# A gated cross-attention block on one core: context in natural order, full-array value products, statistics of a quad one result at a time

## The chip, the cores and the metric

One core of one Trainium2 chip runs the whole kernel. The metric is the device time in microseconds (us) of one execution, lower is better. The engines named below are PE (TensorE, matrix products), DVE (VectorE), ACT (ScalarE), POOL (GpSimd) and SP (SyncE, which here only issues DMAs). Each works through its own list of instructions in order and waits for the others by semaphores.

## The reference

There are 32 items of 64 channels x 512 positions (x) and 32 contexts of 64 x 128 (ctx), all fp32. The 512x512 FFN matrix holds only signs.

```python
x = x + tanh(g_xattn) * xattn(layernorm(x), ctx, Wq, Wk, Wv, Wskip)
x = x + tanh(g_ffn)   * scale * (layernorm(x) @ (2 * kernel - 1))

def xattn(up, down, Wq, Wk, Wv, Wskip):          # per item, C = 64
    q, k, v = Wq @ up, Wk @ down, Wv @ down
    attention = softmax(q.T @ k / sqrt(C))       # 512 x 128, over the context
    return Wskip @ up + (attention @ v.T).T
```

layernorm is over the 512 positions of a row, without gain.

## The kernel before, in words

Two items fill the 128 partitions, so the work goes in 16 pairs (t) and 8 quads of two pairs (q). The matrices are folded first: score_w = Wk.T Wq / 8, and value_w and skip_w are Wv.T and Wskip.T times tanh(g_xattn). From score_w and ctx come the keys (`make_keys`, in three groups of 1, 3 and 4 quads, as ctx arrives in three parts), from value_w and ctx the values (`make_values`).

For a pair t: its rows are measured (`measure_x`, bn_stats on DVE), aggregated (`first_statistics` for the first eight pairs, `statistics` for the rest), the power -0.5 is taken on POOL (`first_rstd_of`, `rstd_of`), and x is normalized in place in `up`, on POOL for pairs 2 to 5 (`normalize_first`, L878) and on DVE otherwise (`normalize`, L702). PE makes eight 128x128 blocks of scores (`scores`, L340), DVE takes their maxima (`maxima`, L707), ACT the exponentials with their sums (`exponentials`, L539), DVE inverts the sums (`invert`), POOL multiplies them in (`divide`, L888), PE turns the probabilities (`turn_probs`, L376) and ACT copies them back (`copy_probs`, L549).

A result u is again 128 rows, two items. PE adds the skip product and attention times values (`skip` L359, `values` L383), DVE adds x from a second copy, `x_all` (`residual`, L717), and measures it (`measure_x1`). `statistics(g)` is one step per round g: it aggregates the pairs to be normalized next and both results of a quad, and POOL takes all powers in one instruction. POOL normalizes the result (`normalize_x1`, L898), ACT rounds it to fp16 (`head`), POOL takes the remainder (`rest`, L906), both halves are turned by DMA transposes (`turn_hi`, `turn_lo`), PE multiplies them by the signs in fp16 (`ffn(u, 0)` and `ffn(u, 1)`, L395), DVE adds up (`result`, L722), SP stores. The last two results are turned on PE instead (`turn_x1`, L423).

No planner is in the program: the order of every engine's list is written out by hand, first call by call, then a loop over quads 4 to 6 (4 to 7 on DVE), then the tail. In PE's loop body one pass holds the scores of quad q, skip and values of quad q-2, the FFN of quad q-3 and the turned probabilities of quad q-1. SP's list is also fixed: the first loads and ctx, then per quad four transposes, a store and the next loads.

The pairs are items 2t and 2t+1, in the order of memory. A quad holds items 4q to 4q+3, and the results of a quad are cut across its pairs: result r holds items 4q+r and 4q+2+r. So x_all and out can't be moved by one DMA over all partitions (each takes one per half), and ctx_in is laid out in two crossed halves, four DMAs per part. A value product uses 64 rows of the array; two of them run side by side in its two halves.

## Time and profile before

| | us |
|---|---|
| median of 3 runs (range) | 115.94 (115.27 to 116.28) |
| the profiled execution | 115.95 |
| its span, first to last instruction | 114.2 |
| busy in it: PE, DVE, POOL, ACT | 101.3, 85.8, 83.9, 74.2 |
| mean granted TensorE clock | 0.954 of 2.4 GHz |

The profiled execution has the median's time, so sums are made against its 115.95 us; 1.75 us of it lie outside the span. A busy time is an average over stages: the table says that PE is busiest over the whole, not that it bounds each stage.

### The profile page before, as it was taken

Reading aid. Unit: us, or ns where it says so; the run is one execution under the profiler, and the core shown is the slowest. Engines: PE = TensorE matmul, PEld = TensorE weight load, DVE = VectorE, ACT = ScalarE, POOL = GpSimd, SP = SyncE. Lnnn points to the kernel's source line nnn. Section 1 sums busy time; section 2 is a strip of 40 time slices with the busy share of each in tenths; the row PEclk is TensorE's granted clock in tenths of the full one; section 3 lists DMA queues with packets and bytes.
Section 4 is the critical chain, followed back from the end, with each engine's and each line's share of the span. In section 5 each row is a group of like instructions: output and inputs, shape, how many; then the busy total and the mean of one; then the engine's idle time right before and its main releaser. Section 6 shows DMA issues by size and latency. Waiting matters only on the chain.

```text
span 114.2 us, 2462 instructions
## 1 busy us (share of the span) xinstructions
PE 101.3 (89%) x768; PEld 60.6 (53%) x768; DVE 85.8 (75%) x200; ACT 74.2 (65%) x311; POOL 83.9 (74%) x91
## 2 busy tenths in 40 slices
PE   6953999989969599989998999999999999997980
PEld 6751976965443455742683367266645436333550
DVE  1575736979999989998997898698778255399560
ACT  0427835688978989799859967994997913522200
POOL 2108757699999997999999869969987997931000
PEclk9999555699999999999999999999999999999999
DMA  2667843999900246935799894468245995655675
GB/s 74 133 219 214 245 167 100 279 256 234 217 29 0 46 92 149 257 62 104 153 307 173 178 261 119 92 142 271 52 97 109 258 176 113 173 95 55 179 193 175
DMA packets 25571, 17.83 MB, mean 156 GB/s; under 512 B 16726, under 2 KB 19542, under 8 KB 25558
## 3 DMA queue, kind: packets, MB, share of 16 engines
q1 hardware_dynamic: 24870, 17.31, 64.0%
q10 hardware_dynamic: 688, 0.36, 1.1%
q8 instruction: 6, 0.10, 0.4%
q14 instruction: 7, 0.06, 0.2%
HBM read 9.80 MB, written 4.19 MB: 123 GB/s over the span
## 4 chain that ended last, share of the span: by engine, by line
PE 45%; DMA 6%; POOL 3%; issue 1%; DVE 1%; POOLq 0%
PE ps_ffn L395 9%; PE ps_attn L383 7%; PE ps_scores L395 6%; PE ps_scores L340 5%; PE ps_attn L359 5%; PE ps_attn L395 5%; PE ps_turned L376 4%; DMA turned_hi<-flat_hi 3%; PE ps_attn L376 3%; DMA turned_lo<-flat_lo 2%; POOL flat_lo L906 2%; PE ps_scores L376 1%; POOL probs L888 1%; DVE x_all L865 1%; POOL x_normed L898 1%
## 5 line engine op out<-in xcount | busy, mean ns | idle before, releaser
L539 ACT ACTIVATE probs<-ps_scores,minus_max 128x128 f32<-128x128 f32 x128 | 45.1, 397 | 5.6 <-DVE minus_max L707 5.6
L888 POOL TENSOR_TENSOR probs<-probs,inv_sums 128x512 f32<-128x512 f32 x32 | 32.9, 1043 | 4.2 <-DVE inv_sums L712 4.2
L539 ACT ACTIVATION_READ_ACCUMULATOR probs<-ps_scores,minus_max 128x1 f32 x128 | 30.4, 237 | 0.0
L340 PE MATMUL ps_scores<-keys,up 64*128 64x128 f32 x256 | 19.6, 306 | 3.4 <-POOL up L878 1.4
L707 DVE TENSOR_REDUCE minus_max<-ps_scores 128x4 f32<-128x512 f32 x32 | 20.6, 676 | 2.0 <-PE ps_scores L340 1.9
L340 PEld LDWEIGHTS ps_scores<-keys,up 64*128 64x128 f32 x256 | 17.3, 210 | 7.4 <-DVE up L702 3.0
L906 POOL TENSOR_TENSOR flat_lo<-x_normed,flat_hi 128x512 f16<-128x512 f32 x14 | 16.1, 1167 | 0.1
L383 PE MATMUL ps_attn<-probs_t,vals 128*64 128x512 f32 x64 | 15.9, 608 | 0.0
L717 DVE TENSOR_TENSOR x<-ps_attn,x_all 128x512 f32<-128x512 f32 x16 | 10.8, 676 | 6.3 <-PE ps_attn L383 6.3
L663 DVE BATCH_NORM_STATS2 x_moments<-up 128x6 f32<-128x512 f32 x16 | 10.6, 677 | 4.2 <-DMA up<-in_x 4.2
L898 POOL TENSOR_SCALAR x_normed<-x,minus_mean,rstd 128x512 f32<-128x512 f32 x14 | 12.6, 904 | 0.6
L556 ACT ACTIVATE flat_hi<-x_normed 128x512 f16<-128x512 f32 x14 | 8.9, 633 | 6.1 <-POOL x_normed L898 5.7
L883 POOL TENSOR_TENSOR rstd<-var_eps,minus_half 128x4 f32<-128x4 f32 (+2 forms) x9 | 7.3, 806 | 7.4 <-DVE var_eps L691 7.3
L549 ACT ACTIVATE probs_t<-ps_turned 128x512 f32<-128x512 f32 x16 | 10.0, 623 | 3.9 <-PE ps_turned L376 3.9
L667 DVE BATCH_NORM_STATS2 x_moments<-x 128x6 f32<-128x512 f32 x16 | 11.0, 690 | 0.3
L376 PE MATMUL ps_turned<-ident,probs 128*128 128x128 f32 x64 | 9.9, 278 | 0.3 <-ACT probs_t L549 0.3
L873 POOL TENSOR_TENSOR first_rstd<-first_var_eps,minus_half 128x1 f32<-128x1 f32 x8 | 4.6, 583 | 7.4 <-DVE first_var_eps L673 7.4
L376 PEld LDWEIGHTS ps_turned<-ident,probs 128*128 128x128 f32 x64 | 7.4, 141 | 5.0 <-POOL probs L888 2.4
L359 PE MATMUL ps_attn<-up,skip_w 64*64 64x512 f32 x64 | 8.7, 613 | 1.2 <-issue 0.8
L383 PEld LDWEIGHTS ps_attn<-probs_t,vals 128*64 128x64 f32 x64 | 3.7, 136 | 9.8 <-issue 7.7
L878 POOL TENSOR_SCALAR up<-up,first_mean_var,first_rstd 128x512 f32<-128x512 f32 x4 | 8.3, 2078 | 0.3
L549 ACT ACTIVATE probs_t<-ps_attn 128x512 f32<-128x512 f32 x10 | 6.3, 627 | 2.6 <-PE ps_attn L376 2.6
(83 smaller groups left out, 150.6 us busy)
## 6 DMA issues: line engine op xcount, KB each, us to landing
up<-in_x SPq DMA_DIRECT2D x16, 256.0 KB, 4.4
x_all<-in_x SPq DMA_DIRECT2D x16, 256.0 KB, 5.1
out<-x_all SPq DMA_DIRECT2D x14, 256.0 KB, 3.3
ctx_in<-in_ctx SPq DMA_DIRECT2D x4, 128.0 KB, 3.1
ctx_in<-in_ctx SPq DMA_DIRECT2D x4, 96.0 KB, 2.6
signs_raw<-in_L_ffn_kernel SPq DMA_DIRECT2D x1, 256.0 KB, 3.0
turned_hi<-flat_hi SPq DMA_TRANSPOSE x14, 2.7
turned_lo<-flat_lo SPq DMA_TRANSPOSE x14, 2.5
```

Of the source, the lines that this page charges most:

```text
L340: mm = pe.matmul(ps_scores[t % 2][b][:, j, :], up[half, t, j * P:(j + 1) * P], keys[b ^ (t % 2)][half, t // 2, :], start=True, stop=True)
L359: pe.matmul(ps_attn[r][halves[p], :], skip_w[rows, :], up[rows, 2 * q + p, :], start=True, stop=False, skip_group_check=True)
L376: mm = pe.transpose(held[:, j * P:(j + 1) * P], probs[:, t % 4, b, j, :], ident[:, :])
L383: mm = pe.matmul(ps_attn[r][half, :], vals[r ^ p][:, p, q, :], probs_t[:, p, r, :], start=False, stop=True, skip_group_check=True)
L395: mm = pe.matmul(sums_to[:, cols], turned[:, u % 2, k, :], signs_sb[:, k, cols], start=part == 0 and k == 0, stop=part == 1 and k == NT - 1)
L539: last = nc.scalar.activation(probs[:, t % 4, b, j, :], ps_scores[t % 2][b][:, j, :], ACT.Exp, bias=minus_max[:, t, b, j:j + 1], accum_out ...
L549: nc.scalar.activation(probs_t[:, t % 2, b, :], turned_bank(t, b)[:, :], ACT.Copy).then_inc(probs_t_ready[b], 1)
L667: nc.vector.bn_stats(x1_moments[:, u, :], x1[:, u, :]).then_inc(x1_measured, 1)
L707: nc.vector.tensor_reduce(minus_max[:, t, b, :], ps_scores[t % 2][b][:, :, :], AX_X, ALU.max, negate=True).then_inc(max_ready, 1)
L888: nc.gpsimd.tensor_tensor(probs[:, t % 4, b, :, :], probs[:, t % 4, b, :, :], inv_sums[:, t, b, :, None].broadcast_to([P, NT, M]), ALU.mul ...
L898: nc.gpsimd.tensor_scalar(x1_normed[:, r, :], x1[:, u, :], minus_mean[:, g, 2 + r:3 + r], rstd[:, g, 2 + r:3 + r], ALU.add, ALU.mult).then ...
L906: nc.gpsimd.tensor_tensor(flat_lo[:, u % 2, :], x1_normed[:, u % 2, :], flat_hi[:, u % 2, :], ALU.subtract).then_inc(lo_ready, 1)
```

## The change

- Pairs and results swap their layout: pair t = 2q+p now holds items 4q+p and 4q+2+p, and a result holds two neighbouring items. One DMA of 128 partitions loads or stores both results of a quad (before, two of 64), and one loads a part of ctx (before, four). The load of a pair is still one DMA; its source, before one run of 128 rows, is now two runs of 64 rows, two items apart.
- The values are full products: value_w is 128x128 with Wv.T in two diagonal blocks and zeros beside them, 16 products of 128 rows in four groups of two quads (before, 32 of 64 rows in two groups of four quads). The groups follow scores(1), and, all three others, scores(2).
- POOL's normalize of pairs 2 to 5 adds a negated mean, which DVE makes in one more small instruction each, where it subtracted the mean.
- From round 4 on `statistics` and `rstd_of` go once for each result of the quad. The count of finished parts is `nth_part`.
- The order of all five lists is changed: the scalars are loaded second, x and residual loads move, in PE's loop the transposes and the FFN's high and low halves of both results are interleaved, ACT's copies go between the exponentials, and DVE and POOL are reordered throughout (measure_x(11) among them, which now stands ahead of normalize(8)).

```diff
-    x_pairs = x.rearrange("(t b) c n -> (b c) t n", b=2)
-
-    ctx_halves = [ctx.rearrange("(q s) c m -> c s q m", s=4)[:, 0::3, :, :],
-                  ctx.rearrange("(q s) c m -> c s q m", s=4)[:, 1:3, :, :]]
-    x_results = x.rearrange("(q p r) c n -> q p c r n", p=2, r=2)
-    out_results = out.rearrange("(q p r) c n -> q p c r n", p=2, r=2)
+    x_pairs = x.rearrange("(q h p) c n -> q p h c n", h=2, p=2)
+    x_results = x.rearrange("(u b) c n -> (b c) u n", b=2)
+    ctx_pairs = ctx.rearrange("(u b) c m -> (b c) u m", b=2)
+    out_results = out.rearrange("(u b) c n -> (b c) u n", b=2)
...
-    VALUE_GROUPS = [(0, 4), (4, 8)]
+    VALUE_GROUPS = [(0, 2), (2, 4), (4, 6), (6, 8)]
...
+        def nth_part(g, r):
+            return g - 1 if g < 4 else 2 * g - 5 + r
...
-                sp.dma_start(up[:, t, :], x_pairs[:, t, :]).then_inc(x_loaded[t], 16)
+                sp.dma_start(up[:, t, :], x_pairs[t // 2, t % 2]).then_inc(x_loaded[t], 16)
             def load_residual(q):
-                for p, half in enumerate(halves):
-                    sp.dma_start(x_all[half, 2 * q:2 * q + 2, :], x_results[q, p]).then_inc(residual_loaded[q], 16)
+                both = slice(2 * q, 2 * q + 2)
+                sp.dma_start(x_all[:, both, :], x_results[:, both, :]).then_inc(residual_loaded[q], 16)
             def load_ctx(k):
-                part = slice(*CTX_PARTS[k])
-                for s in range(2):
-                    for half, held in zip(halves, ctx_halves):
-                        sp.dma_start(ctx_in[half, s, part, :], held[:, s, part, :]).then_inc(ctx_loaded[k], 16)
+                part = slice(2 * CTX_PARTS[k][0], 2 * CTX_PARTS[k][1])
+                sp.dma_start(ctx_in[:, part, :], ctx_pairs[:, part, :]).then_inc(ctx_loaded[k], 16)
...
             load_x(0)
+            for k, scalar in enumerate((g_xattn, g_ffn, scale)):
+                sp.dma_start(gates[:, k:k + 1], scalar[None, :]).then_inc(gates_loaded, 16)
             load_ctx(0)
             load_x(1)
             load_x(2)
-            for k, scalar in enumerate((g_xattn, g_ffn, scale)):
-                sp.dma_start(gates[:, k:k + 1], scalar[None, :]).then_inc(gates_loaded, 16)
             load_ctx(1)
             load_x(3)
             load_ctx(2)
+            load_x(7)
+            load_x(4)
             load_x(5)
-            load_x(4)
-            load_x(7)
+            load_x(9)
+            sp.wait_ge(x_loaded[4], 16)
+            load_x(6)
             sp.wait_ge(x_loaded[7], 16)
             sp.dma_start(signs_raw[:, :, :], signs.rearrange("(k p) f -> p k f", p=P)).then_inc(signs_loaded, 16)
+            load_x(11)
             load_x(8)
-            load_x(10)
-            sp.wait_ge(x_loaded[4], 16)
-            load_x(6)
             load_residual(0)
             load_residual(2)
-            load_x(11)
+            load_x(10)
             load_residual(1)
-            load_x(9)
             for v in range(QUADS - 2):
+                if v + 3 < QUADS:
+                    load_residual(v + 3)
                 turn_hi(2 * v)
                 turn_hi(2 * v + 1)
                 turn_lo(2 * v)
                 turn_lo(2 * v + 1)
-                if v >= 1:
-                    store(v - 1)
                 if 2 * v + 13 < PAIRS:
                     load_x(2 * v + 12)
                     load_x(2 * v + 13)
-                if v + 3 < QUADS:
-                    load_residual(v + 3)
...
-                pe.wait_ge(ctx_loaded[part_of(CTX_PARTS, end - 1)], 64)
+                pe.wait_ge(ctx_loaded[part_of(CTX_PARTS, end - 1)], 16)
                 if k == 0:
                     pe.wait_ge(w_ready, 2)
+                elif k == 1:
                     pe.wait_ge(tanh_ready, 1)
                     pe.wait_ge(scale_ready, 1)
                 else:
-                    for ready in keys_ready:
-                        pe.wait_ge(ready, len(KEY_GROUPS))
-                for i, q in enumerate(range(first, end)):
-                    for s in range(2):
-                        for h in range(2):
-                            cols = slice((s * (end - first) + i) * C, (s * (end - first) + i + 1) * C)
-                            mm = pe.matmul(ps_values[k][h][:, cols], ctx_in[halves[h], s, q, :], value_w[halves[h], :],
-                                           start=True, stop=True)
+                    pe.wait_ge(keys_ready[k - 2], len(KEY_GROUPS))
+                for i, u in enumerate(range(2 * first, 2 * end)):
+                    mm = pe.matmul(ps_values[k][:, i * P:(i + 1) * P], ctx_in[:, u, :], value_w[:, :],
+                                   start=True, stop=True)
                 mm.then_inc(vals_made, 1)
...
             make_values(0)
             make_keys(2)
             scores(2)
+            make_values(1)
+            make_values(2)
+            make_values(3)
             scores(3)
-            make_values(1)
             turn_probs(0, 0)
             turn_probs(0, 1)
             turn_probs(1, 0)
+            turn_probs(1, 1)
             scores(4)
-            turn_probs(1, 1)
             skip(0)
-            turn_probs(2, 0)
             values(0)
             values(1)
+            turn_probs(2, 0)
             turn_probs(2, 1)
...
                 values(2 * v + 1)
+                turn_probs(2 * q - 2, 0)
                 ffn(2 * f, 0)
+                ffn(2 * f + 1, 0)
+                turn_probs(2 * q - 2, 1)
+                turn_probs(2 * q - 1, 0)
                 ffn(2 * f, 1)
-                turn_probs(2 * q - 2, 0)
-                turn_probs(2 * q - 2, 1)
-                ffn(2 * f + 1, 0)
                 ffn(2 * f + 1, 1)
-                turn_probs(2 * q - 1, 0)
                 turn_probs(2 * q - 1, 1)
...
             turn_probs(LAST - 1, 0)
             ffn(LAST - 5, 0)
-            ffn(LAST - 4, 0)
             turn_probs(LAST - 1, 1)
             turn_probs(LAST, 0)
-            ffn(LAST - 5, 1)
+            turn_probs(LAST, 1)
             skip(QUADS - 1)
             values(LAST - 1)
-            turn_probs(LAST, 1)
+            ffn(LAST - 5, 1)
+            ffn(LAST - 4, 0)
             ffn(LAST - 4, 1)
             values(LAST)
+            turn_x1(LAST - 1)
             ffn(LAST - 3, 0)
             ffn(LAST - 3, 1)
-            turn_x1(LAST - 1)
             ffn(LAST - 2, 0)
+            turn_x1(LAST)
             ffn(LAST - 2, 1)
-            turn_x1(LAST)
             ffn(LAST - 1, 0)
             ffn(LAST - 1, 1)
...
             for q in range(4, QUADS - 1):
                 exponentials(2 * q, 0)
                 exponentials(2 * q, 1)
+                copy_probs(2 * q - 2, 0)
                 exponentials(2 * q + 1, 0)
+                copy_probs(2 * q - 2, 1)
                 exponentials(2 * q + 1, 1)
-                copy_probs(2 * q - 2, 0)
-                copy_probs(2 * q - 2, 1)
                 head(2 * q - 4)
+                copy_probs(2 * q - 1, 1)
+                copy_probs(2 * q - 1, 0)
                 head(2 * q - 3)
-                copy_probs(2 * q - 1, 0)
-                copy_probs(2 * q - 1, 1)
...
+                if t in POOL_PAIRS:
+                    nc.vector.tensor_scalar(first_minus_mean[:, t:t + 1], first_mean_var[:, t, 0:1], -1.0, None, ALU.mult)
...
             def statistics(g, results=(0, 1)):
-                cols = slice(round_columns(g).start + results[0], 3 + results[-1])
+                cols = slice(round_columns(g).start if results[0] == 0 else 3, 3 + results[-1])
                 for p in range(2):
-                    if scales_x(g):
+                    if scales_x(g) and results[0] == 0:
                         dve.wait_ge(x_measured, 2 * g + 3 + p)
                         nc.vector.bn_aggr(mean_var[:, g, p, :], x_moments[:, 2 * g + 2 + p, :])
                 for r in results:
                     dve.wait_ge(x1_measured, 2 * g - 3 + r)
                     last = nc.vector.bn_aggr(mean_var[:, g, 2 + r, :], x1_moments[:, 2 * g - 4 + r, :])
-                done = min(g, QUADS) - 1 + (results[-1] if g > QUADS else 0) + (g > QUADS)
                 last.then_inc(aggregated, 1)
-                dve.wait_ge(aggregated, done)
+                dve.wait_ge(aggregated, nth_part(g, results[-1]))
...
                 residual(2 * v)
                 measure_x1(2 * v)
+                statistics(q, (0,))
+                residual(2 * v + 1)
                 invert(2 * q)
-                residual(2 * v + 1)
                 measure_x1(2 * v + 1)
-                statistics(q)
+                statistics(q, (1,))
                 if 2 * q + 4 < PAIRS:
                     measure_x(2 * q + 4)
                     measure_x(2 * q + 5)
-                result(2 * f)
                 if 2 * q + 2 < PAIRS:
                     normalize(2 * q + 2)
                     normalize(2 * q + 3)
                 invert(2 * q + 1)
+                result(2 * f)
...
             normalize(0)
+            measure_x(1)
             copy_keys(0, 1)
-            measure_x(1)
+            first_statistics(1)
             measure_x(2)
-            first_statistics(1)
             maxima(0, 0)
+            normalize(1)
             first_statistics(2)
-            normalize(1)
             maxima(0, 1)
             measure_x(3)
             copy_keys(1, 1)
             first_statistics(3)
             maxima(1, 0)
-            copy_values(0, 0)
+            maxima(1, 1)
             invert(0)
-            maxima(1, 1)
+            copy_values(0)
             copy_keys(2, 0)
             copy_keys(2, 1)
             maxima(2, 0)
             invert(1)
             measure_x(4)
             maxima(2, 1)
-            copy_values(0, 1)
             first_statistics(4)
-            copy_values(1, 1)
+            copy_values(1)
+            measure_x(5)
             maxima(3, 0)
             invert(2)
-            measure_x(5)
             first_statistics(5)
-            copy_values(1, 0)
             maxima(3, 1)
+            copy_values(2)
+            copy_values(3)
             measure_x(6)
             maxima(4, 0)
+            maxima(4, 1)
             measure_x(7)
-            maxima(4, 1)
+            first_statistics(6)
+            invert(3)
+            residual(0)
+            residual(1)
+            measure_x1(0)
             dve.wait_ge(tanh_ready, 1)
             dve.wait_ge(scale_ready, 1)
             nc.vector.tensor_tensor(ffn_gain[:, :], tanh_gates[:, 1:2], ffn_scale[:, :], ALU.mult).then_inc(gain_ready, 1)
-            residual(0)
-            invert(3)
-            measure_x1(0)
-            residual(1)
             measure_x1(1)
             statistics(2)
             maxima(5, 0)
-            first_statistics(6)
             first_statistics(7)
-            measure_x(8)
-            invert(4)
             maxima(5, 1)
             residual(2)
...
+            measure_x(11)
             normalize(8)
             normalize(9)
             dve.wait_ge(gain_ready, 1)
             result(0)
             invert(7)
-            measure_x(11)
...
-                nc.gpsimd.tensor_scalar(up[:, t, :], up[:, t, :], first_mean_var[:, t, 0:1], first_rstd[:, t:t + 1],
-                                        ALU.subtract, ALU.mult).then_inc(up_ready_of_pool, 1)
+                nc.gpsimd.tensor_scalar(up[:, t, :], up[:, t, :], first_minus_mean[:, t:t + 1], first_rstd[:, t:t + 1],
+                                        ALU.add, ALU.mult).then_inc(up_ready_of_pool, 1)
...
             for q in range(4, QUADS - 1):
                 v = q - 2
+                rstd_of(q, 0, slice(round_columns(q).start, 3))
                 divide(2 * q, 0)
-                rstd_of(q, q - 1, round_columns(q))
+                rstd_of(q, 1, slice(3, 4))
                 normalize_x1(2 * v)
                 normalize_x1(2 * v + 1)
+                rest(2 * v)
                 divide(2 * q, 1)
-                rest(2 * v)
                 rest(2 * v + 1)
```

## Rows read from the trace of the kernel before

**Rows 1.** Stretches of the span: length, busy us of each engine, granted clock, DMA share, GB/s.
```profile
core 0: us, PE busy (x) PEld busy (x) DVE busy (x) ACT busy (x) POOL busy (x), PEclk, DMA share, GB/s
0.00:11.00 11.00, 6.98 (x56) 5.49 (x56) 5.76 (x18) 3.82 (x14) 3.39 (x10) 1.00 0.57 158
11.00:22.00 11.00, 11.00 (x100) 9.14 (x96) 6.57 (x14) 6.02 (x32) 6.91 (x6) 0.53 0.64 192
22.00:30.00 8.00, 7.38 (x78) 5.08 (x76) 7.24 (x17) 7.10 (x34) 7.90 (x10) 1.00 1.03 243
30.00:40.00 10.00, 7.46 (x66) 4.02 (x64) 9.53 (x23) 8.53 (x36) 9.79 (x12) 1.00 0.23 51
...
69.00:79.50 10.50, 10.21 (x81) 5.91 (x80) 8.71 (x23) 8.50 (x39) 9.28 (x10) 1.00 0.63 153
20.00:20.50 0.50, 0.50 (x8) 0.50 (x8) 0.34 (x1) 0.00 (x0) 0.00 (x0) 0.50 1.11 393
...
6.00:34.70 28.70, 24.26 (x228) 18.02 (x232) 21.87 (x51) 19.10 (x93) 21.65 (x21) 0.82 0.71 191
```

**Rows 2.** Timeline of the first 11 us: start, duration, engine, line, operation [idle before it].
```profile
1.18 2.48 SPq L227 DMA_DIRECT2D ctx_in<-in_ctx  x4
...
3.71 1.06 SPq L217 DMA_DIRECT2D up<-in_x  x2
...
5.75 2.62 SPq L227 DMA_DIRECT2D ctx_in<-in_ctx  x4
...
6.75 1.33 DVE L663 BATCH_NORM_STATS2 x_moments<-up 128x6 f32<-128x512 f32 x2 [0.54 <-DMA up<-in_x]
...
10.32 0.88 PE L308 MATMUL ps_attn<-ctx_in,score_w 64*64 64x384 f32 x8 [2.19 <-DMA ctx_in<-in_ctx]
```

**Rows 3.** The chain that ended last, in order of time: start, us, what.
```profile
58.48 1.99 PE ps_scores L340 x32
...
69.09 1.99 PE ps_scores L340 x32
```

**Rows 4.** Timeline from 21 to 48 us, the steps that follow each other.
```profile
21.04 2.04 POOL L888 TENSOR_TENSOR probs<-probs,inv_sums 128x512 f32<-128x512 f32 x2 [1.89 <-DVE inv_sums L712]
...
32.79 1.16 PE L340 MATMUL ps_scores<-keys,up 64*128 64x128 f32 x16 [1.13 <-POOL up L878]
...
34.68 0.68 DVE L707 TENSOR_REDUCE minus_max<-ps_scores 128x4 f32<-128x512 f32 x1
...
47.33 2.06 PE L340 MATMUL ps_scores<-keys,up 64*128 64x128 f32 x32
```

**Rows 5.** The value products, groups by line and shape: busy us, mean ns.
```profile
L327 PE MATMUL ps_ffn<-value_w,ctx_in 64*128 64x64 f32 x16 | 3.5, 411 | 0.0
...
L327 PE MATMUL ps_attn<-value_w,ctx_in 64*128 64x64 f32 x32 | 2.0, 276 | 0.0
```

**Rows 6.** POOL's two kinds of normalize by source line: ns min/median/max, first and last start.
```profile
L878 POOL TENSOR_SCALAR up<-up,first_mean_var,first_rstd x4: 2077/2078/2079, 10.2 to 30.7; 128x512 f32<-128x512 f32 x4
...
L898 POOL TENSOR_SCALAR x_normed<-x,minus_mean,rstd x14: 762/769/1285, 35.7 to 97.3; 128x512 f32<-128x512 f32 x14
```

**Rows 7.** Small steps of the statistics, groups by line and shape.
```profile
L673 DVE TENSOR_SCALAR first_var_eps<-first_mean_var 128x1 f32<-128x1 f32 x8 | 1.2, 154 | 0.3
...
L883 POOL TENSOR_TENSOR rstd<-var_eps,minus_half 128x1 f32<-128x1 f32 x2 | 1.1, 550 | 3.4 <-DVE var_eps L691 3.4
```

**Rows 8.** Timeline: PE in the tail.
```profile
104.94 1.02 PE L395 MATMUL ps_scores<-signs_sb,turned_hi 128*128 128x512 f16 x4 [0.79 <-DMA turned_hi<-flat_hi]
```

**Rows 9.** SP's DMA queue: packets, MB, share of 16 engines.
```profile
q1 hardware_dynamic: 24870, 17.31, 64.0%
```

**Rows 10.** Timeline: the last measured pairs and the power behind them.
```profile
66.31 1.28 DVE L663 BATCH_NORM_STATS2 x_moments<-up 128x6 f32<-128x512 f32 x2
...
66.48 1.01 POOL L883 TENSOR_TENSOR rstd<-var_eps,minus_half 128x4 f32<-128x4 f32 x1 [0.80 <-DVE var_eps L691]
```

More of the change, by code:

```diff
@@ L306, in make_keys @@
                 for s in range(2):
-                    for h in range(2):
-                        mm = pe.matmul(ps_keys[h][halves[h ^ s], 0:(end - first) * M], score_w[halves[h], :],
-                                       ctx_in[halves[h], s, first:end, :].rearrange("p q m -> p (q m)"),
+                    for p, rows in enumerate(halves):
+                        mm = pe.matmul(ps_keys[p][halves[s], 0:(end - first) * M], score_w[rows, :],
+                                       ctx_in[rows, 2 * first + s:2 * end:2, :],
                                        start=True, stop=True, skip_group_check=True)
@@ L340, in scores @@
                         mm = pe.matmul(ps_scores[t % 2][b][:, j, :], up[half, t, j * P:(j + 1) * P],
-                                       keys[b ^ (t % 2)][half, t // 2, :], start=True, stop=True)
+                                       keys[t % 2][half, t // 2, :], start=True, stop=True)
                 mm.then_inc(scores_made, 1)
@@ L579, in _ @@
             act.wait_ge(tanh_ready, 1)
-            for held, w in zip(w_turned, (value_w, skip_w)):
-                nc.scalar.activation(w[:, :], held, ACT.Identity, scale=tanh_gates[:, 0:1]).then_inc(w_ready, 1)
+            act.wait_ge(consts_set, 3)
+            for half in halves:
+                last = nc.scalar.activation(value_w[half, half], w_turned[0][half, :], ACT.Identity,
+                                            scale=tanh_gates[half, 0:1])
+            last.then_inc(w_ready, 1)
+            nc.scalar.activation(skip_w[:, :], w_turned[1], ACT.Identity,
+                                 scale=tanh_gates[:, 0:1]).then_inc(w_ready, 1)
             exponentials(0, 0)
@@ L801, in _ @@
             normalize(7)
+            measure_x(8)
+            invert(5)
             maxima(6, 0)
+            maxima(6, 1)
+            maxima(7, 0)
+            residual(3)
             measure_x(9)
[L804 to L807 removed]
             measure_x1(3)
             statistics(3)
+            invert(6)
             measure_x(10)
[L811 removed]
             maxima(7, 1)
+            measure_x(11)
             normalize(8)
@@ L846, in _ @@
             measure_x1(LAST - 2)
-            statistics(QUADS)
-            result(LAST - 5)
+            statistics(QUADS, (0,))
+            statistics(QUADS, (1,))
             residual(LAST - 1)
```

119 lines of the change are left out of this document (58 added, 61 removed).

## The prediction, made before the changed kernel was run

> **What bounds the kernel now.** I read the table of stretches first, then the timeline backwards from the point where PE stops waiting, then the chain. The stretches show four regimes. Up to 11 us everything waits for the first loads: PE is busy 7.0 us and no engine more. From 11 to 22 us PE is busy all the time, at a granted clock of 0.53, that is mostly at the lower of its two levels, 1.2 GHz, which it was put on after it had sat idle for 2.19 us [rows 1, 2]. From 22 to 47 us POOL (7.90 of 8.00, 9.79 of 10.00) and DVE (7.24, 9.53) have hardly a gap, while PE idles 2.5 us of 10 [rows 1]. From 47 us on the chain runs on PE alone, one quad in 10.6 us (from 58.48 to 69.09 [rows 3]); at 69 to 79.5 us POOL has 1.2 us and DVE 1.8 us of 10.5 to spare [rows 1].
>
> The timeline says how these are joined. The second part of ctx takes SP 2.62 us to issue, in four DMAs, and keys(1) start only at 10.32, after a wait for it of 2.19 us [rows 2]. PE then works at the low clock through keys, scores(1), value products, keys(2) and scores(2). On DVE the inverse sums of pair 1 stand behind the first maxima of pair 2, so POOL's two divides of pair 1 wait 1.89 us and start at 21.04. From there POOL has a row of work up to the normalize of pair 5, for which PE waits until 32.79; maxima(5,0) follow at 34.68; and DVE's full list from there ends in the normalize of pair 8 and scores(8) at 47.33 [rows 4]. A gain has to be made before 47.33, or on PE after it.
>
> **Front, loads.** The part of ctx that PE waits for needs one issue. One DMA takes the place of four, so a part of ctx costs SP a quarter of 2.48 or 2.62 us, about 0.65. SP is through with x0 by 1.18. Then come the scalars, 0.98 us (the gap between 4.77, where x2 is issued, and 5.75), ctx's first part, 0.65, x1 and x2, 1.06, and the second part, 0.65: issued by 4.5 us instead of 8.37 [rows 2]. Before, it had landed 1.95 us after its last issue; with x1 and x2 close ahead of it in the queue I allow 3.5. So keys(1) can start at about 8 instead of 10.32. Scores(1) then wait for the normalize of pair 1, which is measured about 0.7 us earlier than at 6.75 (issued at 2.8 instead of 3.71) and gets its place in DVE's list sooner. I take scores(1) at 9.5, where they started at 11.1, after keys(1)'s 0.88 us [rows 2].
>
> **Front, PE.** An fp32 product is two instructions. The 32 value products before are 64: 32 of them, in two banks side by side, took 3.5 us at the low clock, the other 32 took 2.0 us at the full one, 0.062 us each [rows 5]. A full product has no neighbour in the other half of the array and 128 columns instead of 64. Its instruction lies between those 0.062 us and twice that, the time in which one half takes one; I take 0.125, so the 32 that are left cost 4.0 us at the full clock, against 5.5 paid before. Only a quarter, 1.0 us, stands ahead of keys(2), where 3.5 us stood: 2.5 us earlier. With the 2.19 us idle mostly gone, PE has no such gap ahead of 11 us, and I expect the clock to stay at 2.4 GHz through most of 11 to 22 us. That would halve keys(2) and scores(2) too, but by then DVE sets the pace, so I count none of it. Copies of values stay four, of the same size; zeroing value_w and a second small activation lie in idle time ahead of the first maxima.
>
> **Front, POOL.** Normalize with subtract takes 2078 ns on every call, whatever runs beside it; the other normalize of the same shape, with add, 769 ns in the median [rows 6]. The type, size and second operation are the same, so I put the 1.31 us down to the first operation. Four calls, 5.2 us of POOL; those of pairs 4 and 5 lie in the gapless stretch, 2.6 us. DVE pays four instructions of 0.154 us, 0.6 us [rows 7]. The gain of a call lies between nothing (another reason for the 2078) and 1.31 us; the spread of the second row, up to 1285, comes beside other work and stands in its mean too.
>
> **Front, sum.** POOL: divides of pair 1 at about 17 instead of 21.04, then 2.6 us saved, so scores(5) could start at 26 instead of 32.79. What is late next is DVE. From 6.0 to 34.7 us it is busy 21.87 of 28.70 us [rows 1]; with 0.6 us more, and 0.3 for the two small steps of first_statistics(6) that are moved ahead [rows 7], maxima(5,0) can't come before 28.8. I add 1.2 us of waits that no order takes away (aggregate after measure, first maxima after the first scores): 30.0 instead of 34.7, a lead of 4.7 us. From there to 47.33 DVE is the bound (9.53 of 10.00 us), its work is the same, but measure_x(11), 0.68 us as each such step (1.33 for two [rows 2]), moves ahead of the normalize of pair 8. Lead at scores(8): 4.0 us. Bounds: 2.5 us, if the two DMA-fed steps come no earlier and only POOL's 2.6 us count; 6 us, if DVE fills every gap and the clock holds.
>
> **The loop.** PE's products in a pass are the same; the change interleaves transposes and FFN halves, still with two switches to fp16 products and two back, so the 10.6 us of a pass stay. The low halves now come after both high halves, which gives POOL's remainders and their transposes more time; PE's four passes hold small waits only, and I take 0.1 us from each, 0.4. Statistics one by one: POOL runs one more power, 0.55 us, and DVE two small steps and a wait, 0.4 us, per quad [rows 7]. POOL has 1.2 us to spare in 10.5, DVE 1.8 [rows 1], so both are hidden; what was queued behind is named below. On DVE result(2f) moves behind both normalizes and now stands before the next result and the maxima: I charge 0.2 us per quad for PE waits at the normalize or at skip, 0.6 us. Copies on ACT between the exponentials delay the last ones by 1.2 us, and the scores that reuse the bank come 3 us later.
>
> **SP.** Residuals, stores and ctx are half or a quarter of the issues. SP now waits for x4 ahead of x6, and for x7 ahead of the signs, with x11, x8, two residuals and x10 queued behind; these waits end with loads that come earlier than before. A residual's one issue, about 0.65 us, now stands ahead of the transposes of its pass, which wait for ACT and POOL anyway, and the store behind the loads: hidden, 0.65 us a pass if it weren't.
>
> **The tail.** The turned high half of result 13 waits for ffn(11,1), which frees its buffer, and costs PE 0.79 us at 104.94 [rows 8]. ffn(11,1) stays where it was in time, but turn_x1(14) now comes before ffn(12), and turn_x1(15) before ffn(13,1), so I take 0.4 of the 0.79 us back. Sum: 4.0 + 0.4 - 0.6 + 0.4 = 4.2 us. Against the profiled execution's 115.95, equal to the median: **111.7 us**.
>
> **Rivals.** *Loads on few rings* (slower). A load of a pair is now two runs of 64 rows. If the 256 KB are split over two of the 16 DMA engines, each carries 128 KB. The best half microsecond moved 393 GB/s, 24.6 per engine [rows 1], so a load takes 5.3 us and 16 of them 85 us on those two, plus their sixteenth of the rest, 17.31 MB less 4.19 in all [rows 9], of which about 0.3 MB lie ahead of the last pair, 12 us. The last pair would land at about 100 us. It was measured by 67.6 [rows 10], 48 us before the end, so the time would be about 148 us. It decides at three engines or fewer: there a load takes 3.6 us, and 16 of them with those 12 us fill the 67 us. For it: nothing in the trace has an outer count below 64 except the scalars, so the trace can't exclude it. Against it: the runs of 2 KB and their number are the same as before, and every DMA of 64 or 128 rows in the trace shares one queue that reached nearly the full rate. I give it 0.18. The Trainium skill (DMA: Bandwidth & Descriptors, section "Why a DMA increments its semaphore by 16 and not by 1") says that the number of engines is the largest up to 16 that divides the outermost count of both sides; by that rule, with an outermost count of 2, this rival holds, and no row here shows such a transfer.
>
> *POOL takes PE's place in the loop* (no gain kept). POOL's list in a pass now begins with a power that waits for DVE's statistics, and divide(2q,0), normalize_x1, the remainders and the other divides queue behind it. Its wait for them was 0.80 us [rows 10]; 9.3 us of work, 0.55 more and two such waits are 11.4 us against 10.6 of PE. At 0.8 us in four passes the lead of 4.2 shrinks to 1, 115 us. Against it: the first part is ready one residual and one measure earlier, and these divides aren't used until the next pass. 0.12.
>
> *All front gaps filled.* The clock holds, DVE has no gap: 6 us in place of 4 at 47.33, so 109.5 or less. 0.14. *The change of operation isn't what made POOL slow*: 2.6 us less, 114.3. 0.06. The forecast has 0.50.
>
> **Numbers.** The range is 107.5 to 117.0; it leaves out the rings and little else. A measurement of this kernel can tell about 1% from no change. Faster by over 1%: 0.50 + 0.14 + 0.03 of POOL's and 0.05 of the operation's, with a little of the rest, 0.74. Within 1%: 0.07. Slower: the rings 0.18 and a worse POOL 0.01, 0.19.
>
> **What would show it.** keys(1) at about 8 us and granted clock near 1 from 11 to 22; POOL's normalize of pairs 2 to 5 at about 770 ns [rows 6]; maxima(5,0) near 30 and scores(8) near 43.3 us; after that 10.5 to 10.6 us a quad with PE in the chain. The rings would show as DVE waiting for x at every measure. POOL's rival would show as PE waiting for divides or normalized pairs, and a quad of over 11 us. The forecast fails on the front if DVE's list has gaps that I don't see, since its order is read here without the waits of the new one.

## The result and the profile after

The changed kernel takes 172.36 us in the median of 4 executions (171.49 to 172.93), the kernel before 115.6 (113.87 to 116.28): a ratio of 1.504, 95% interval 1.483 to 1.524. The profiled execution has 171.86 us and a span of 170.1. The forecast was 111.7 us. Ratios with an interval compare the faster group of executions of each kernel; the kernel before scatters between 112.6 and 117.6, so for small effects I give medians and the lowest execution as well.

The page after, with the slices of the DMA engines, the packets and SP's queue, which answers to [rows 9]:

```profile
DMA  1213241111131191528125950995714755235464
GB/s 29 80 63 112 70 131 44 53 47 49 49 101 49 46 260 49 218 93 95 35 52 161 73 119 33 276 63 125 242 35 93 247 80 171 55 72 168 79 242 134
DMA packets 24963, 17.82 MB, mean 105 GB/s; under 512 B 16118, under 2 KB 18934, under 8 KB 24950
q1 hardware_dynamic: 24262, 17.31, 45.7%
```

Up to 60 us thirteen of fourteen DMA digits are 1 to 3, that is tenths of the 16 engines. Two stretches in which only loads run (length, busy us of each engine, clock, DMA share, GB/s) stand against the 192 to 243 GB/s of [rows 1]:

```profile
14.00:17.00 3.00, 0.73 (x6) 0.52 (x3) 1.13 (x4) 1.17 (x5) 0.36 (x1) 1.00 0.14 49
17.00:20.00 3.00, 0.00 (x0) 0.00 (x0) 0.00 (x0) 0.00 (x0) 0.19 (x1) 1.00 0.13 49
```

A share of 0.13 is two engines of 16, and 49 GB/s is twice the 24.6 of one engine. The packets say the same. 24 fewer DMAs of 16 engines take 384 packets off the former 25571; the other 224 missing are 14 for each of 16 pair loads, which have 2 engines where they had 16. The Trainium skill (DMA: Bandwidth & Descriptors, section "Why a DMA increments its semaphore by 16 and not by 1") derives the engines from the outermost count, 2 here; the trace agrees.

DVE's timeline shows the pairs coming one by one, where [rows 2] had x1 and x2 measured together at 6.75, and the last pair at 116 us (before: [rows 10]). From 57 us on no measure of x waits for its load any more; the last line has no wait in brackets:

```profile
9.40 0.69 DVE L662 BATCH_NORM_STATS2 x_moments<-up 128x6 f32<-128x512 f32 x1 [8.14 <-DMA up<-in_x]
15.40 0.69 DVE L662 BATCH_NORM_STATS2 x_moments<-up 128x6 f32<-128x512 f32 x1 [3.60 <-DMA up<-in_x]
20.77 0.69 DVE L662 BATCH_NORM_STATS2 x_moments<-up 128x6 f32<-128x512 f32 x1 [4.21 <-DMA up<-in_x]
...
116.03 1.28 DVE L662 BATCH_NORM_STATS2 x_moments<-up 128x6 f32<-128x512 f32 x2
```

SP's issues, which took half a microsecond each, are now blocked, and with them all that follows in its list (start, duration; the 22.50 us hold a wait for pair 4 too):

```profile
6.43 5.22 SPq L225 DMA_DIRECT2D ctx_in<-in_ctx  x1
...
19.89 22.50 SPq L217 DMA_DIRECT2D up<-in_x  x5
42.43 5.20 SPq L260 DMA_DIRECT2D signs_raw<-in_L_ffn_kernel  x1
...
84.96 1.10 SPq L217 DMA_DIRECT2D up<-in_x  x2
...
100.55 1.11 SPq L217 DMA_DIRECT2D up<-in_x  x2
```

The chain that ended last answers to [rows 3]. Until 125 us it hangs twice on a transpose; then a quad takes 10.2 us on PE (125.36 to 135.59), where 10.5 to 10.6 were forecast:

```profile
92.18 9.02 DMA turned_hi<-flat_hi
...
108.33 9.92 DMA turned_hi<-flat_hi
...
125.36 1.99 PE ps_scores L334 x32
...
135.59 1.99 PE ps_scores L334 x32
```

### The profile page after: what moved, and what is told of

Read it like the earlier page. It is cut to its first block and busy times, and to the rows that moved or that the text cites. A ratio compares the mean times of both kernels' runs of the same rounds, so it can differ in the third digit from the quotient of the medians.

```text
span 170.1 us, 2382 instructions
## 1 busy us (share of the span) xinstructions
PE 113.1 (67%) x736; PEld 67.8 (40%) x736; DVE 86.7 (51%) x215; ACT 75.7 (45%) x312; POOL 79.5 (47%) x96
## 5 line engine op out<-in xcount | busy, mean ns | idle before, releaser
L334 PE MATMUL ps_scores<-keys,up 64*128 64x128 f32 x256 | 22.9, 340 | 12.4 <-POOL up L881 7.6
L534 ACT ACTIVATION_READ_ACCUMULATOR probs<-ps_scores,minus_max 128x1 f32 x128 | 27.7, 216 | 0.0
L334 PEld LDWEIGHTS ps_scores<-keys,up 64*128 64x128 f32 x256 | 20.3, 242 | 16.4 <-POOL up L881 7.8
L717 DVE TENSOR_TENSOR x<-ps_attn,x_all 128x512 f32<-128x512 f32 x16 | 10.9, 688 | 21.6 <-DMA x_all<-in_x 14.9
L886 POOL TENSOR_TENSOR rstd<-var_eps,minus_half 128x1 f32<-128x1 f32 (+3 forms) x14 | 9.5, 683 | 18.3 <-DVE var_eps L691 18.2
L376 PE MATMUL ps_attn<-probs_t,vals 128*64 128x512 f32 x64 | 16.9, 642 | 0.0
L369 PE MATMUL ps_turned<-ident,probs 128*128 128x128 f32 x64 | 11.5, 308 | 6.0 <-DVE vals L657 6.0
L388 PE MATMUL ps_ffn<-signs_sb,turned_hi 128*128 128x512 f16 x28 | 8.9, 448 | 9.6 <-DMA turned_hi<-flat_hi 9.6
L901 POOL TENSOR_SCALAR x_normed<-x,minus_mean,rstd 128x512 f32<-128x512 f32 x14 | 11.4, 827 | 0.0
L306 PE MATMUL ps_attn<-ctx_in,score_w 64*64 64x128 f32 (+2 forms) x24 | 3.3, 642 | 12.1 <-DMA ctx_in<-in_ctx 9.2
L712 DVE RECIPROCAL inv_sums<-sums 128x8 f32<-128x8 f32 x16 | 3.1, 193 | 13.0 <-ACT probs L534 13.0
```

The lines of the kernel that those rows point to most:

```text
L334: mm = pe.matmul(ps_scores[t % 2][b][:, j, :], up[half, t, j * P:(j + 1) * P], keys[t % 2][half, t // 2, :], start=True, stop=True)
L369: mm = pe.transpose(held[:, j * P:(j + 1) * P], probs[:, t % 4, b, j, :], ident[:, :])
L376: mm = pe.matmul(ps_attn[r][half, :], vals[:, u, half], probs_t[:, p, r, :], start=False, stop=True, skip_group_check=True)
L388: mm = pe.matmul(sums_to[:, cols], turned[:, u % 2, k, :], signs_sb[:, k, cols], start=part == 0 and k == 0, stop=part == 1 and k == NT - 1)
L534: last = nc.scalar.activation(probs[:, t % 4, b, j, :], ps_scores[t % 2][b][:, j, :], ACT.Exp, bias=minus_max[:, t, b, j:j + 1], accum_out ...
L717: nc.vector.tensor_tensor(x1[:, u, :], ps_attn[u % 2][:, :], x_all[:, u, :], ALU.add).then_inc(x1_ready, 1)
```

## Experiments

All medians are of 4 to 12 executions; the kernel before, run beside them 7 to 19 times, had 116.46, 115.9, 115.8 and 115.48 us in the four groups. The diffs show the lines that matter; where a pair has two DMAs, the waits for it go from 16 to 32.

**Two DMAs for a pair** (two_loads), the changed kernel otherwise:

```diff
-                sp.dma_start(up[:, t, :], x_pairs[t // 2, t % 2]).then_inc(x_loaded[t], 16)
+                for h, half in enumerate(halves):
+                    sp.dma_start(up[half, t, :], x_pairs[t // 2, t % 2, h]).then_inc(x_loaded[t], 16)
```

> The changed kernel with each x pair loaded by two DMAs of 64 rows in place of one whose source is two separate runs of 64 rows. Theory A (the one DMA with an outermost count of 2 is served by 2 of the 16 DMA engines, and all of the loss hangs on that): the time falls to the forecast of the front and the loop, 111.7 us (107.5 to 117.0), the DMA packets rise from 24963 by 16 x (32 - 2) = 480 to about 25443, the measuring of x no longer waits for loads 5.4 us apart. Theory B (the new pairing, load order or order of the steps is the cause, not the number of engines): it stays above 150 us. Theory C (the engines explain only the 36 us that my rival priced, and something else the rest): about 136 us.

Measured: 111.86 us (110.44 to 113.52). Theory A to the packet:

```profile
DMA packets 25443, 17.83 MB, mean 161 GB/s; under 512 B 16598, under 2 KB 19414, under 8 KB 25430
up<-in_x SPq DMA_DIRECT2D x32, 128.0 KB, 3.0
```

The whole loss hangs on this one line. What everything else in the change is worth is less sure. In medians it is 4.6 us, and 4.2 were forecast. Two later versions, which differ from two_loads in the order or the queue of loads alone, have intervals (below), and their ratios of 0.982 and 0.977 are 2.0 to 2.6 us; the lowest executions, 110.44 against 112.56, give 2.1.

**An outermost dimension that is contiguous** (before_outer2, before_outer8), in the kernel before:

```diff
-    x_pairs = x.rearrange("(t b) c n -> (b c) t n", b=2)
+    x_pairs = x.rearrange("(t b) (d c) n -> t (b d) c n", b=2, d=1)      # 8: d=4
```

> The kernel before, the same rows in the same places and the same order of work, but the source of each x pair's load is written with an outermost dimension of 2 over 64 rows. Theory A (the outermost count sets how many DMA engines serve a load): 14 packets fewer for each of 16 loads (25571 - 224 = 25347), each load takes about 5.3 us by itself, and the kernel slows to 148 to 172 us. Theory B (layout or order of the changed kernel): 115.6 us, within 1%. If the two dimensions are joined again on the way to the chip because they are contiguous, packets stay 25571 and the run says nothing on A.

> As the run before, with an outermost dimension of 8 over 16 rows. Theory A: 8 engines for each load, 25571 - 16 x 8 = 25443 packets, a load of 256 KB at 8 x 24.6 GB/s in 1.3 us in place of 0.7 us; loads in the first 11 us land about 0.6 us later and the rest is hidden: 115.6 to 118 us. Theory B: 115.6 us, and packets as before.

Measured: 114.99 us (113.3 to 116.72) and 115.55 (112.48 to 116.4), packets 25571 in both. The dimensions were joined again, so neither says anything on the engines; they serve below as two more traces of the kernel before.

**Runs that can't be joined** (before_runs2, 4, 8, 16). In the kernel before a pair is read as so many runs of rows with as many rows skipped between them. Rows then meet context that isn't theirs, so the results are others, but the work is the same:

```diff
-    x_pairs = x.rearrange("(t b) c n -> (b c) t n", b=2)
+    x_pairs = x.rearrange("(q h p) c n -> q p h c n", h=2, p=2)                  # 2 runs
+    x_pairs = x.rearrange("(q k) (s r) n -> q s k r n", k=4, s=2)                # 4 runs
+    x_pairs = x.rearrange("(q b) (a s r) n -> q s (b a) r n", b=4, a=2, s=2)     # 8; 16: a=4
```

> The kernel before with only the source rows of the x pair loads changed: each pair is two runs of 64 rows that lie 128 rows apart, so the outermost count is 2 and cannot be joined. (The pairs then stand with context that isn't theirs: the results are others, the work is the same.) Theory A (the outermost count of the source sets the number of DMA engines, and this alone makes the loss): 25571 - 16 x 14 = 25347 packets, pair loads about 5.3 us apart, and a time of 148 (my rival's price) to 172 us (the changed kernel). Theory B (the loss needs the changed kernel's load order or its large residual and context loads as well): well under 148 us, 120 to 140. Theory C (layout is no matter): 115.6 us.

> As the run before with four runs of 32 rows a pair, 64 rows apart. Theory A: 4 engines for each load, 25571 - 16 x 12 = 25379 packets, at 24.6 GB/s each 2.7 us a load. In the loop a pair is wanted every 5.3 us, so that is hidden; in the first 11 us three pairs and the context want it at once: 117 to 122 us. Theory B (it is not the count but that the source isn't one run): as slow as two runs.

> As the run before with eight runs of 16 rows a pair. Theory A: 8 engines, 25571 - 16 x 8 = 25443 packets, 1.3 us a load in place of 0.7 us, mostly hidden: 115.6 to 118 us. Theory B: as slow as two runs.

> As the run before with sixteen runs of 8 rows a pair. Theory A: all 16 engines as in the kernel before, 25571 packets, within 1% of its time. Theory B (any load whose source isn't one run is served badly): slower, as two runs.

| runs in a pair's source | packets | median us (range) | DVE waits for x, us |
|---|---|---|---|
| 2 | 25347 | 175.63 (175.0 to 176.38) | 49.8 |
| 4 | 25379 | 140.69 (139.68 to 141.55) | 26.2 |
| 8 | 25443 | 121.94 (120.15 to 122.24) | 11.4 |
| 16 | 25571 | 114.25 (113.53 to 116.85) | 6.1 |

The kernel before waits 4.2 us for x. The counts of packets are those expected, to the last one; two runs took 3.6 us more than the 172 that I had as the most. Two stretches with little but pair loads under way, of two runs and of four, show two and four engines at 24 GB/s each:

```profile
36.00:40.00 4.00, 1.71 (x32) 1.56 (x29) 0.00 (x0) 0.62 (x4) 1.31 (x2) 0.90 0.13 47
```

```profile
22.00:25.00 3.00, 2.02 (x28) 1.28 (x22) 2.94 (x7) 2.39 (x14) 3.00 (x3) 1.00 0.26 98
```

The rows are still 2 KB each, so it isn't the size of a run's pieces, and sixteen runs cost nothing. But four and eight runs cost 25 and 6 us, where I expected 1 to 6 and at most 2. At 24.6 GB/s per engine the 16 loads last 85, 43, 21 and 11 us with 2, 4, 8 and 16 engines: over the last, 75, 32 and 11 us more, of which the kernel pays 60, 25 and 6 (over 115.9). Loads on few engines are hardly hidden here.

**Only late or only early pairs slow** (after_front2, after_late2). The first diff, the two DMAs, for pairs under 8 alone (after_front2, so the late pairs stay slow) or from 8 on alone (after_late2, the early ones stay slow).

> The changed kernel with the first eight x pairs loaded by two DMAs of 64 rows and the last eight by one as in the change. In the changed kernel the scores of the ninth pair start 46.7 us later than with all pairs on two DMAs (90.83 against 44.15 us), and the two quads after them take 17.4 and 17.1 us in place of 11.3 and 10.9 us. Theory A (slow pairs cost where they are wanted, and what is queued behind them on the same engines is late with them): the front's part goes, the two quads keep their 12 us: 120 to 130 us. Theory B (any pair on two engines blocks the DMA queue from the start): over 140 us. Theory C (late pairs are hidden): within 2% of 111.9 us.

> The changed kernel with the first eight x pairs loaded by one DMA as in the change and the last eight by two. Theory A: the 12 us of the two later quads go, and of the front's 46.7 us the part of pairs 9 to 12 (4 loads of 5.4 us, 21.6 us); what stays is 8 x 5.4 us of loads in the front: 135 to 150 us. Theory B: the front is lost whole, 155 to 162 us. Both losses added, this run's and that of the run with only late pairs on one DMA, are then smaller than or equal to the 60 us of the changed kernel.

Measured: 138.78 us (135.59 to 139.99) and 143.41 (142.65 to 143.98; ratio to before 1.262, interval 1.251 to 1.273). The two losses, 26.9 and 31.6 us over 111.86, add up to 58.5 of the changed kernel's 60.5. That late pairs alone cost 27 was outside each expectation (8 to 18, nothing, or 28 and more); the other run lies in theory A's range. DVE waits only 5.3 us for pairs there; the chain of after_front2 shows what is late:

```profile
58.68 10.19 DMA turned_hi<-flat_hi
...
76.05 10.09 DMA turned_hi<-flat_hi
```

In the kernel before the median transpose takes 2.5 to 2.7 us. Here two take 10 us each from issue to landing, and DVE waits 13.2 us for residuals. It is a few that are late: in the changed kernel, too, the median is 2.5 to 2.8 us.

**Late pairs from another queue** (late_on_act, and late_on_act_two with two DMAs for each):

```diff
+            def load_late(t):
+                act.dma_start(up[:, t, :], x_pairs[t // 2, t % 2]).then_inc(x_loaded[t], 16)
...
             exponentials(0, 1)
+            load_late(8)          # and so on to exponentials(7, 1), load_late(15)
```

> The changed kernel with the first eight x pairs by two DMAs on SP's queue, and the last eight by one DMA each as in the change, but issued on ScalarE's queue, one behind each of the first eight pairs of exponentials. Theory A (what is late is queued behind slow pairs in SP's one queue): with no slow pair on SP's queue the transposes and residuals land in 2.5 to 5.5 us again and the time is 112 to 118 us. Theory B (the two engines serve both queues in turn or in order and are simply full, 4 MB / 16 x 8 pairs = 2 MB more on two engines): transposes and residuals are late as before and the time stays at 130 to 140 us.

> Control: as the run before with the late pairs by two DMAs of 64 rows, also on ScalarE's queue. Both theories: near the kernel with all pairs on two DMAs from SP (111.9 us), plus what 16 issues of about 0.6 us each cost ScalarE between 10 and 41 us, of which it is idle some 20%: 112 to 118 us.

Measured: 134.6 us (134.04 to 135.08; ratio 1.187, interval 1.179 to 1.195) and 111.69 (110.35 to 112.35; ratio 0.982, interval 0.970 to 0.995). Another queue gives back 4 of 27 us. No slow load is on SP's queue now, and its transposes are late all the same:

```profile
46.50 11.70 DMA turned_lo<-flat_lo
...
62.63 9.77 DMA turned_hi<-flat_hi
```

ACT issues its slow loads from 11.26 to 55.28 us. The packets of its queue in the trace move 40 GB/s from 46 to 72 us, and the last slow one starts at 71.8. Both late transposes (landed by 58.2 and 72.4) fall in that time, and after it the chain hangs on no transpose any more. So for the larger part it isn't the order of SP's queue; that the two engines which serve the slow loads are full, and the transposes' shares on them wait, is the reading that fits, though the trace doesn't name the engine of a packet. ACT's own issues were blocked too (four of them for 5.3, 3.2, 7.5 and 3.9 us), which this run doesn't take apart. Spread over all engines the same 16 issues on ACT cost nothing.

**The add alone, and the rest without it** (before_add; two_loads_sub, which is two_loads with POOL's subtract back):

```diff
-                nc.gpsimd.tensor_scalar(..., first_mean_var[:, t, 0:1], first_rstd[:, t:t + 1],
-                                        ALU.subtract, ALU.mult)
+                nc.gpsimd.tensor_scalar(..., first_minus_mean[:, t:t + 1], first_rstd[:, t:t + 1],
+                                        ALU.add, ALU.mult)
```

> The kernel before with one part of the change alone: the four pairs that POOL normalizes use an add of a negated mean in place of a subtract, and VectorE makes the negated mean with one more instruction for each (4 x 0.154 us). Theory A (POOL is the bound between 22 and 30 us and each shortened step brings its end forward): the four instructions fall from 2.08 to 0.77 us, and the time falls by 1.5 to 2.6 us, to 113.0 to 114.1 us. Theory B (VectorE or TensorE sets the end of that stretch): within 1% of 115.6 us. Theory C (the port that the two engines share makes VectorE slower while POOL is faster): 116 us or more.

> The kernel with all x pairs on two DMAs, with POOL's normalize of four pairs back at a subtract of the mean (2.08 us each for 0.77) and VectorE's negated mean left out. Theory A (POOL's steps were the front's bound and the add is what the front gained): 2.0 to 3.5 us slower than with the add, 114 to 115.5 us, that is near the kernel before. Theory B (the shorter way of the values and the earlier context carried it): within 1% of 111.9 us.

Measured: 113.64 us (111.21 to 114.89) for the add alone, in theory A's range; 113.61 (112.82 to 115.41; ratio to before 0.999, interval 0.993 to 1.005) for the rest alone, between the two expectations. In medians each is worth 2.2 to 2.8 us, both together (two_loads) 4.6; by the interval the rest alone is worth nothing, and the add 1.4 to 2.4 by the lowest executions (111.21 against 112.56, 110.44 against 112.82). So these runs don't settle what the rest is worth. The profiles of before_add and of two_loads_sub have, for POOL's normalize of the first pairs:

```profile
L881 POOL TENSOR_SCALAR up<-up,first_minus_mean,first_rstd 128x512 f32<-128x512 f32 x4 | 3.1, 768 | 0.3
```

```profile
L879 POOL TENSOR_SCALAR up<-up,first_mean_var,first_rstd 128x512 f32<-128x512 f32 x4 | 8.3, 2082 | 0.3
```

and with the subtract PE waits again where it waited in [rows 4]:

```profile
30.82 1.16 PE L334 MATMUL ps_scores<-keys,up 64*128 64x128 f32 x16 [1.36 <-POOL up L879]
```

**The second context part earlier** (before_add_ctx in before_add; in two_loads_ctx the scalars, there loaded second, move behind it as well):

```diff
             load_x(1)
-            load_x(2)
+            load_ctx(1)
             for k, scalar in enumerate((g_xattn, g_ffn, scale)):
                 sp.dma_start(gates[:, k:k + 1], scalar[None, :]).then_inc(gates_loaded, 16)
-            load_ctx(1)
+            load_x(2)
```

> The kernel with all x pairs on two DMAs, with the second context part issued right behind the second pair and the third pair and the three gate scalars behind it. In its trace the second keys wait 2.41 us for that context (10.41 us) and my forecast had them at 8 us. Theory A (the wait for that context holds the second scores and through them POOL's first divisions): the keys at 8.0 to 8.8 us and 0.5 to 1.5 us off the time, 110.4 to 111.4 us. Theory B (POOL and VectorE bound the front from 22 us on whatever comes earlier, or the later third pair costs what the context gains): within 0.5 us of 111.9 us.

> The kernel before with the add in POOL's normalize and, as a second edit, the second context part issued ahead of the gate scalars and the third pair. The earlier context was worth 1.0 us at the ninth scores in the kernel with two DMAs a pair (44.15 to 43.19 us). Theory A (the gains add): 0.5 to 1.0 us under the kernel with the add alone, 112.6 to 113.1 us. Theory B (here POOL's start hangs on the probabilities, not on that context): within 0.5 us of 113.6 us.

Measured: 111.35 us (110.2 to 113.71; ratio to before 0.977, interval 0.968 to 0.986), with keys(1) at 9.03 us, where 8.0 to 8.8 were expected, and the ninth scores at 43.19 instead of 44.15; against two_loads 0.5 us, less than the scatter. It has the lowest median of all versions run. The same edit in before_add costs 2 us: 115.62 (115.08 to 115.81; ratio to before 1.020, interval 1.016 to 1.025), slower than both theories had it. Its timeline shows a wait that I had not looked for. On DVE the measure of pair 2 stands ahead of the normalize of pair 1, and pair 2 now lands last (with the lower clock level behind it, see below; the two aren't taken apart):

```profile
10.88 0.69 DVE L664 BATCH_NORM_STATS2 x_moments<-up 128x6 f32<-128x512 f32 x1 [3.59 <-DMA up<-in_x]
...
13.29 2.08 PE L341 MATMUL ps_scores<-keys,up 64*128 64x128 f32 x16 [2.83 <-DVE up L705]
```

## Why the prediction was wrong

**The step that failed** is the cost of nothing for the pair loads whose source became two runs of 64 rows: it stood as the rival *Loads on few rings* at 0.18, and it is what happened. The argument against it, that the runs of 2 KB and their number stay the same, was no argument: before_runs2 and before_runs16 have the same 2 KB rows and differ by 61 us. Before_runs2 alone, in the kernel before, gives 175.63 us, and two_loads takes the changed kernel from 172.36 to 111.86. The Trainium skill's rule on the count, cited in the prediction, spoke for the rival, and no row of the trace spoke against it; 0.18 was too low for that.

**The rival was also too cheap** (148 for 172 us), and its sum has the wrong path. I let the end of the last pair's load set the time: 100 us, and 48 behind it. In numbers the last pair was measured at 116 and the rest took 54. But DVE waits for no pair after 56.76, so it isn't that load which sets the end. Set against two_loads, 46.7 of the 59.5 us of span are lost before scores(8) (90.83 for 44.15), where DVE waits 38.0 us for pairs and 14.9 for residuals. Another 12.3 go in the next two quads (34.5 us for 22.1), where PE waits 4.97 and 4.62 us for transposes of 9.02 and 9.92 us:

```profile
90.83 2.06 PE L334 MATMUL ps_scores<-keys,up 64*128 64x128 f32 x32
...
101.33 1.86 PE L388 MATMUL ps_ffn<-signs_sb,turned_hi 128*128 128x512 f16 x4 [4.97 <-DMA turned_hi<-flat_hi]
...
118.38 1.86 PE L388 MATMUL ps_ffn<-signs_sb,turned_hi 128*128 128x512 f16 x4 [4.62 <-DMA turned_hi<-flat_hi]
```

So the rival had the cause right and the path wrong: it had no term for a front that waits for each pair, nor for other transfers that come late beside the slow ones. Its turning point, three engines or fewer, was wrong as well: four cost 25 us. There too DVE waits for pairs, 26.2 us in all; how much of the 25 is late transposes wasn't taken apart.

**Front, loads.** In two_loads, where the rest of the forecast can be read, keys(1) start at 10.41 after a wait of 2.32 us, not at 8: with two DMAs a pair SP has issued that part by 6.6 instead of 4.5. Scores(1) came at 11.90 for 9.5.

```profile
10.41 1.56 PE L307 MATMUL ps_attn<-ctx_in,score_w 64*64 64x384 f32 x8 [2.32 <-DMA ctx_in<-in_ctx]
11.90 2.08 PE L335 MATMUL ps_scores<-keys,up 64*128 64x128 f32 x16
```

**Front, PE.** The price of a full product was right: 16 instructions in 1.9 us at the full clock, 0.12 each.

```profile
L323 PE MATMUL ps_attn<-value_w,ctx_in 128*128 128x128 f32 x16 | 1.9, 275 | 0.0
```

The clock did not hold through 11 to 22 us: 0.78 there, with keys(1) at 1.56 us for 0.88 behind the idle 2.32. Nor is that idle what decides, as I had it: two_loads_ctx has none ahead of keys(1) and a granted clock of 0.50 from 9 to 11 us. The level mattered more than I counted. The last keys are a good probe, the same eight instructions in each kernel, 1.98 us at the lower level and 1.09 at the upper. This is the row of the kernel before's trace in before_outer8, and that of two_loads:

```profile
17.27 1.98 PE L308 MATMUL ps_attn<-ctx_in,score_w 64*64 64x512 f32 x8
```

```profile
15.87 1.09 PE L307 MATMUL ps_attn<-ctx_in,score_w 64*64 64x512 f32 x8
```

The four traces with 1.98 us (before, before_outer2, before_outer8, before_add_ctx) have spans of 114.0 to 114.9 us; the six with 1.09 to 1.26 (before_runs16, before_add, two_loads and its three variants) have 109.2 to 111.7. With equal work, before_runs16 is 2.3 to 3.2 us shorter than the first three. Why an execution has the one level or the other wasn't tested.

**Front, POOL.** Right: 767 to 773 ns for 2078, and before_add alone puts scores(5) at 29.35 instead of 32.79 and scores(8) at 43.88 instead of 47.33. These 3.4 us hold the clock's part too; against before_runs16 (45.98), which has the upper level, the add is worth 2.1, and between two_loads_sub and two_loads 1.1 (45.28 to 44.15). I had 2.6.

**Front, sum.** Maxima(5,0) at 31.61, for 30.0; scores(8) at 44.15, for 43.3: a lead of 3.2 us for 4.0, within the bounds of 2.5 to 6. Against before_runs16 (45.98), which has the upper level as two_loads has, the lead is 1.8. In two_loads:

```profile
31.61 0.69 DVE L708 TENSOR_REDUCE minus_max<-ps_scores 128x4 f32<-128x512 f32 x1
```

```profile
44.15 2.06 PE L335 MATMUL ps_scores<-keys,up 64*128 64x128 f32 x32
...
76.50 2.06 PE L335 MATMUL ps_scores<-keys,up 64*128 64x128 f32 x32
```

**The loop and the tail.** Three quads take 32.35 us in two_loads (44.15 to 76.50), 32.23 before; the tail 34.1 for 34.6. So -0.1 and +0.5, for -0.2 and +0.4. POOL's rival in the loop did not come. The sum, 3.6 us of span for 4.2, takes 115.95 to 112.4, and the profiled execution of two_loads has 112.44; its median of 111.86 lies 0.2 from the forecast's 111.7. That closeness is in part luck, and it holds only with a second DMA for each pair. The sum has no term for the clock, but the trace that it starts from has the lower level: before_runs16, with the work of the kernel before and the upper level, is 2.5 us shorter than that trace, so about 1.1 of the 3.6 us is left for the terms that the forecast put at 4.2.

## What to carry to other kernels

When a rearranged access splits one run of rows into a few, count the runs before anything else: here two, four and eight runs cost 60, 25 and 6 us, sixteen nothing, and in the case of two, two DMAs of one run each took all of it back. A load on few engines is not only late itself; transposes and other loads issued beside it are late too, and moving it to another queue gave back only 4 of 27 us. And before a load is moved ahead, look through each engine's list for the step that waits for the load it overtakes.

## What the hardware showed that I had not expected

- A DMA whose source had k separate runs of rows (k = 2, 4) moved 47 and 98 GB/s; a contiguous outer dimension of 2 or 8 was joined and left the packets at 25571.
- While slow loads were outstanding, SP's next issue was blocked for 5.2 us also when it was for another transfer (the signs, at 42.43), and an issue on ACT's queue for up to 7.5 us.
- The slowest transposes from SP's queue took 9.8 and 11.7 us, for 2.5, with the slow loads on ACT's queue.
- In before_outer8 the granted clock reads 1.00 between 11 and 22 us while the last keys take 1.98 us, the time of the lower level: durations of a known product are the surer sign.

```profile
11.00:22.00 11.00, 11.00 (x108) 8.31 (x100) 6.07 (x14) 6.36 (x34) 7.09 (x6) 1.00 0.74 216
```
